# Feed-forward steps placed among the attention work, with samples handled in pairs

**Profile.** One profiled execution on the slowest core, in us unless ns is written; L12 is line 12 of the kernel. 1 busy time (PEld: TensorE's weight loads), 2 busy tenths in 40 slices (PEclk: granted clock), 3 DMA queues, 4 the chain that ended last, 5 costly groups with the idle time before them and its releaser, 6 DMA issues.

```text
span 431.4 us, 9573 instructions
## 1 busy us (share of the span) xinstructions
PE 416.9 (97%) x3526; PEld 346.5 (80%) x3526; DVE 294.7 (68%) x860; ACT 249.0 (58%) x498; POOL 172.0 (40%) x258
## 2 busy tenths in 40 slices
PE   7986999999999999999999999999999999999996
PEld 6976999989999999855669597697777766667786
DVE  0556789889898888745888356576388777666553
ACT  1243544466555654679765747737466777666662
POOL 2345533345666466730255042242235433444100
PEclk9999899999999999999999899999999999999999
DMA  7998699868999965866675240330521233332111
GB/s 215 238 236 184 148 250 224 189 163 179 192 195 208 199 174 116 157 189 136 155 90 153 39 129 2 74 74 0 74 58 39 53 74 74 87 74 64 44 32 59
DMA packets 80145, 54.40 MB, mean 126 GB/s; under 512 B 64355, under 2 KB 70348, under 8 KB 80003
## 3 DMA queue, kind: packets, MB, share of 16 engines
q1 hardware_dynamic: 80099, 53.80, 55.6%
HBM read 30.66 MB, written 7.94 MB: 89 GB/s over the span
## 4 chain that ended last, share of the span: by engine, by line
PE 89%; DMA 3%; ACT 2%; issue 2%; SPq 2%; DVE 1%; POOL 0%; DVEq 0%; ACTq 0%
PE bank L541 21%; PE bank L765 8%; PE bank L767 8%; PE bank L766 8%; PE bank L741 5%; PE bank L743 5%; PE bank L742 5%; PE bank L744 5%; PE bank L745 5%; PE bank L599 3%; PE bank L602 3%; PE bank L823 2%; DMA xt<-v 2%; PE bank L601 2%; PE bank L806 2%
## 5 line engine op out<-in xcount | busy, mean ns | idle before, releaser
L1389 DVE SCALAR_TENSOR_TENSOR glo<-g,up,ghi 128x512 f16<-128x512 f32 (+2 forms) x108 | 82.3, 768 | 65.8 <-ACT ghi L955 65.7
L946 ACT ACTIVATE g<-bank,b_sb,down 128x512 f32<-128x512 f32 (+2 forms) x108 | 81.0, 753 | 45.7 <-PE bank L745 45.6
L765 PE MATMUL bank<-w2hi,ghi 128*128 128x192 f16 (+2 forms) x414 | 101.9, 246 | 0.0
L766 PE MATMUL bank<-w2lo,ghi 128*128 128x192 f16 (+2 forms) x414 | 101.8, 246 | 0.0
L767 PE MATMUL bank<-w2hi,glo 128*128 128x192 f16 (+2 forms) x414 | 101.8, 246 | 0.0
L955 ACT ACTIVATE ghi<-g,up 128x512 f16<-128x512 f32 (+2 forms) x108 | 75.0, 699 | 0.0
L541 PE MATMUL bank<-wtok_sb,xa_sb 128*128 128x192 f32 x384 | 69.3, 331 | 1.4 <-DMA xa_sb<-in_xa 1.4
L541 PEld LDWEIGHTS bank<-wtok_sb,xa_sb 128*128 128x128 f32 x384 | 61.9, 191 | 1.8 <-DMA xa_sb<-in_xa 1.7
L1093 POOL TENSOR_TENSOR v<-x,v 128x512 f16<-128x512 f32 (+2 forms) x18 | 20.6, 1143 | 91.7 <-ACT v L918 91.7
L1078 POOL TENSOR_TENSOR v<-x,v 128x384 f16<-128x384 f32 x32 | 29.2, 912 | 57.0 <-ACT v L891 57.0
L599 PE MATMUL bank<-v,pp 128*128 128x193 f16 x160 | 37.3, 249 | 6.2 <-issue 4.6
(11 more groups left out here) (186 smaller groups left out, 857.0 us busy)
## 6 DMA issues: line engine op xcount, KB each, us to landing
xa_sb<-in_xa SPq DMA_DIRECT2D x32, 384.0 KB, 3.6
xb_sb<-in_xb SPq DMA_DIRECT2D x16, 384.0 KB, 5.1
out_ab<-h SPq DMA_DIRECT2D x15, 384.0 KB
aout_sb<-in_aout SPq DMA_DIRECT2D x5, 576.0 KB, 4.9
h<-in_txtb SPq DMA_DIRECT2D x16, 90.0 KB, 4.1
xt<-v SPq DMA_TRANSPOSE x82, 3.7
ain_sb<-in_ain SPq DMA_DIRECT2D x2, 576.0 KB, 5.4
ain_sb<-in_ain SPq DMA_DIRECT2D x3, 288.0 KB, 3.3
```

The costliest lines, as they stand in the source:

```text
L765: eng.matmul(out, hi, w2hi[:, q, :], start=(q == 0), stop=False)
L766: eng.matmul(out, hi, w2lo[:, q, :], start=False, stop=False)
L946: eng.activation(g32[:, u % 4, 0:N], ps_f1[u % 4][:, 0:N], ACT.Gelu, bias=b1_sb[:, q:q + 1], scale=down[:, 0:1]).then_inc(gelu_done, 1)
L1389: eng.scalar_tensor_tensor(glo[:, s % 2, q, 0:N], g32[:, u % 4, 0:N], up[:, 3:4], ghi[:, s % 2, q, 0:N], ALU.mult, ALU.subtract).then_inc( ...
```

**Starting point.**

| what | value |
|---|---|
| median of 3 runs | 431.7 us (431.31 to 432.51) |
| the profiled execution: its time, and its span | 433.18 us, 431.4 us |
| TensorE busy | 416.9 us (97%), 3526 matmuls |
| VectorE busy | 294.7 us (68%) |
| ScalarE busy | 249.0 us (58%) |
| GpSimd busy | 172.0 us (40%) |
| moved by DMA | 54.40 MB, mean 126 GB/s |
| chain that ended last | TensorE 89%, DMA 3% of the span |

**Task.**

```
h = patches(x) @ W + b                      # 32 samples, 196 rows of 192, inner size 768
h = concatenate([h, txt], axis=1)           # 77 more rows: 273 per sample
n = layernorm(h);  h = h + softmax(causal(n @ n.T / sqrt(192))) @ n
n = layernorm(h)
patch rows (all but the first 6 of a sample):
    h = h + gelu(n @ fc1.T + b1) @ fc2.T + b2              # 192 -> 768 -> 192
class rows (the first 6): unit-norm gate picks one of two routes;
    each route is one of 5 small networks 192 -> 768 -> 192 (atom_in, atom_out)
    h = h + chosen route * its probability
```

**Change tried.** The list of slots becomes a list of pairs of samples, p = -2 to 15. From pair 5 on, a pair also runs feed-forward step s = p - 5, so that 11 of the 18 steps lie among the attention work; the other 7 follow. The banks of PSUM are given out anew: one for the scores, one for `tokens_b`, one for `tokens_a` from sample 14 on, two for the first layer and one for the second while both kinds of work run. The gelu buffers `g32`, `ghi`, `glo` get memory of their own; `aout_sb` and `ain1_sb` now share memory with attention buffers and are loaded after attention. The sums of the last rows with themselves (`own_scores`, `own_values`) are spread over samples 6 to 16. The class work is placed at steps 12 to 18.

```diff
+LAG = 5
+NF = NP - LAG
+TWO_BANKS = 2 * LAG + 4
+CC_FIRST = 6
...
+        aout_sb = sb("aout_sb", [128, NATOM, KH, D], F32, bctx)
+        ain1_sb = sb("ain1_sb", [DH, NATOM, HID], F32, bctx)
...
-        ps_a, ps_b, ps_s, ps_o, ps_oc = [bank[0], bank[2]], [bank[1], bank[7]], [bank[3], bank[6]], bank[4], bank[5]
+        ps_a, ps_b, ps_s, ps_o, ps_oc = [bank[0], bank[7]], bank[1], bank[2], bank[3], bank[4]
...
-        ps_f1 = [bank[1], bank[7], bank[0], bank[2]]
-        ps_f2 = [bank[4], bank[5]]
+        ps_f1 = [bank[5], bank[6], bank[0], bank[2]]
+        ps_f2 = [bank[7], bank[1]]
...
+        def schedule(pair, step, mid_step):
+
+            for p in range(-2, NP):
+                pair(p)
+            for c in range(NF, last_step + 1):
+                step(c)
+                if c in mid_step:
+                    mid_step[c]()
...
+        def hidden_bank(u):
+
+            return ps_f1[u % 4 if u >= NF * KH else u % 2]
+
+        def first_bank(n):
+
+            return ps_a[n % 2 if n < TWO_BANKS else 0]
```

The sync engine's queue:

```diff
+            def pair(p):
+                s = p - LAG
+                store_last_rows(2 * p - 2)
+                store_last_rows(2 * p - 1)
+                if p > 0 and p % 4 == 0:
+                    store_class_rows(p // 4 - 1)
+                load_first(2 * p + 6)
+                turn(2 * p + 2)
+                load_first(2 * p + 7)
+                load_second(p + 3)
+                turn(2 * p + 3)
+                if p in late_loads:
+                    late_loads[p]()
+                if p >= 0 and p % 2 == 0 and p // 2 + 2 < NB // 4:
+                    load_text(p // 2 + 2)
+                store_rows(s - 2)
+                turn2(s + 1)
...
+            def load_at_once():
+                load_classes()
+                load_rows_c()
+                load_aout(0, NATOM)
+
+            schedule(pair, step, {NF: load_at_once, last_step: class_out})
```

`load_classes` now also loads `ain1`, all of `ain2` and the biases. TensorE:

```diff
+                else:
+                    tokens_a(a + 4)
+                    tokens_b(p + 2)
+                    scores(a)
+                    if b + 4 < NB:
+                        tokens_a(b + 4)
                     else:
+                        fc2_half(s - 1, 0)
+                    scores(b)
+                    values(a)
+                    first_layer(s, 0)
+                    first_layer(s, 1)
+                    values(b)
+                    if b + 4 < NB:
+                        fc2_half(s - 1, 0)
+                    first_layer(s, 2)
+                    first_layer(s, 3)
+                    fc2_half(s - 1, 1)
+                    first_layer(s, 4)
+                    first_layer(s, 5)
...
+                if u >= NF * KH + 4:
                     eng.wait_ge(gelu_done, u - 3)
+                elif u >= NF * KH + 2:
+                    eng.wait_ge(ha_ready, NB)
+                    eng.wait_ge(p_exp, 2 * NB)
+                elif after(u, 2):
+                    eng.wait_ge(gelu_done, u - 1)
...
+            def fc2_half(s, half):
...
+                if s < NF - 1:
+                    if s or half:
+                        eng.wait_ge(y_ready, 4 * s + 2 * half)
...
+            schedule(pair, step,
+                     {NF + 2: turn_classes, NF + 3: lambda: class_hidden(0, 3), NF + 4: lambda: class_hidden(3, NATOM),
+                      NF + 5: lambda: class_outputs(0), NF + 6: lambda: class_outputs(1), NF + 7: classes_back})
```

ScalarE, pairs 5 to 15 (in pair 4: `weights(0)`, `high_rows(0)`, `weights(1)` before the last `keep_last_rows`):

```diff
+                exponents(a)
+                high_parts(a + 2)
+                exponents(b)
+                keep_last_rows(a)
+                gelus(s, 0, 2)
+                keep_last_rows(b)
+                high_parts(b + 2)
+                if s == 0:
+                    weights(2)
+                    weights(3)
+                gelus(s, 2, 4)
+                high_rows(s + 1)
+                gelus(s, 4, KH)
```

VectorE, pairs 5 to 15, and the class pieces:

```diff
+                    outputs(s - 2, 1)
+                    low_gelu(s - 1, 4)
+                    normalise(a + 2)
+                    first_tile(a + 4)
+                    low_gelu(s - 1, 5)
+                    second_tile(a + 4)
+                    second_tile(b + 4)
+                    normalise(b + 2)
+                    low_probs(a)
+                    first_tile(b + 4)
+                    aggregate(a + 4)
+                    aggregate(b + 4)
+                    low_probs(b)
+                    add_attention(a)
+                    own_low_probs(a)
+                    moments(s + 2)
+                    low_gelu(s, 0)
+                    add_attention(b)
+                    low_gelu(s, 1)
+                    normalise2(s + 2)
+                    outputs(s - 1, 0)
+                    low_gelu(s, 2)
+                    low_gelu(s, 3)
...
+            schedule(pair, step,
+                     {NF + 1: rows_and_sums, NF + 2: columns_and_rows, NF + 3: class_squares, NF + 4: class_gates,
+                      NF + 7: classes_sum})
```

More of the change, by code:

```diff
@@ L74, in valid, with own_score_of, own_value_of @@
     return 0 <= n < last
+def own_score_of(n):
+    g = (n - CC_FIRST) // 2
+    return g if n % 2 == 0 and 0 <= g < NC else None
+def own_value_of(n):
+    return own_score_of(n - 2)
 def after(n, least):
@@ L424, in load_weights, with load_aout @@
                     eng.dma_start(b2_sb[:, :], b2).then_inc(ld_fc2, 16)
[L426 to L440, removed]
+            def load_aout(first, last):
+                for a in range(first, last):
+                    eng.dma_start(aout_sb[:, a], aout[:, a]).then_inc(ld_aout, 16)
             def turn2(s):
@@ new lines, in load_ain1, with load_class_biases, load_first @@
+            def load_ain1(a, b):
+                eng.dma_start(ain1_sb[:, a:b, :], ain1[:, a:b, :]).then_inc(ld_ain[0], 16)
+            def load_class_biases():
+                for dst, src in ((abin_sb[:, :, :], abin), (about1_sb[:, :], about1), (about2_sb[:, :], about2)):
+                    eng.dma_start(dst, src).then_inc(ld_ain[0], 16)
+            def load_first(n):
+                if not 4 <= n < NB:
+                    return
+                eng.wait_ge(toka_done, n - 3)
+                eng.dma_start(xa_sb[:, n % 4], xa[n]).then_inc(ld_xa[n % 4], 16)
@@ new lines, in load_second, with store_last_rows @@
+            def load_second(n):
+                if not 2 <= n < NP:
+                    return
+                eng.wait_ge(tokb_done, n - 1)
+                eng.dma_start(xb_sb[:, n % 2], xb[n]).then_inc(ld_xb[n % 2], 16)
+            def store_last_rows(i):
+                if not valid(i, NB):
+                    return
+                eng.wait_ge(oc_kept, i + 1)
+                eng.dma_start(attn_c[i * MC:(i + 1) * MC].rearrange("p r d -> (p r) d"),
+                              ac[:, i % 2, :]).then_inc(st_ac[i % 2], 16)
@@ new lines, in store_class_rows, with store_rows @@
+            def store_class_rows(g):
+                eng.wait_ge(attn_added, 16 * (g + 1))
+                eng.dma_start(rows_cls[:, 8 * g:8 * g + 8, :], h[0:NCLS, 16 * g:16 * g + 15:2, :]).then_inc(st_cls[g], 16)
+            def store_rows(s):
+                if not valid(s, last_step):
+                    return
+                n, m = tiles(s)
+                if s < N_STEP - 1:
+                    eng.wait_ge(y_ready, tiles_before(s) + n)
+                    eng.dma_start(out_ab[s], rows_some(s, 0, 4)).then_inc(st_out, 16)
+                    return
+                for first in range(0, n, 2):
+                    last = min(first + 2, n)
+                    eng.wait_ge(y_ready, tiles_before(s) + last)
+                    g = 4 * (s - N_STEP)
+                    dst = out_c[0:m, g + first:g + last, :] if s >= N_STEP else out_ab[s, :, first:last]
+                    eng.dma_start(dst, rows_some(s, first, last)).then_inc(st_out, 16)
@@ L504, in step @@
             def step(c):
[L505 to L520 removed]
+                turn2(c + 1)
+                if c == NF:
+                    store_rows(c - 2)
+                store_rows(c - 1)
             def class_out():
@@ L534, in _ @@
             for _ in range(WARM_UP):
-                warm = eng.transpose(ps_s[1][:, 0:64].bitcast(F16), ident[:, :], ident[:, :])
+                warm = eng.transpose(bank[7][:, 0:64].bitcast(F16), ident[:, :], ident[:, :])
             warm.then_inc(warmed, 1)
@@ L557, in tokens_a, with tokens_b @@
                 if after(n, 2):
-                    eng.wait_ge(ha_ready, n - 1)
-                patch_products(ps_a[n % 2], xa_sb[:, b]).then_inc(toka_done, 1)
-            def tokens_b(n, first, last):
+                    eng.wait_ge(ha_ready, n - 1 if n < TWO_BANKS else n)
+                patch_products(first_bank(n), xa_sb[:, b]).then_inc(toka_done, 1)
+            def tokens_b(n):
                 b = n % 2
@@ L565, in tokens_b @@
                     return
[L566 to L572, removed]
+                eng.wait_ge(ld_xb[b], (n // 2 + 1) * 16)
+                if after(n, 1):
+                    eng.wait_ge(hb_ready, 2 * n)
```

(269 more changed lines are left out.)

271 lines of the change are left out of this document (101 added, 170 removed).

**After the run.** The edit cost 20.5% of the run time.

| | before | after |
|---|---|---|
| median | 431.5 us (4 runs, 430.68 to 432.51) | 522.1 us (4 runs, 518.58 to 523.38) |
| ratio | 1 | 1.205 (95% interval 1.201 to 1.210) |
| the profiled execution: time, span | 433.18, 431.4 us | 523.38, 521.6 us |
| mean granted clock | 0.992 | 0.928 |
| TensorE busy | 416.9 us (97%) | 436.9 us (84%) |

The change makes the kernel 90 us slower. The number of matmuls is the same (3526). First the page of the kernel after: engines, slices, the granted clock and the DMA rates, with the two groups of TensorE that now have idle time before them.

What follows compares the result with a forecast made beforehand. TensorE was taken as the limit nearly everywhere, so only its waits could change: 431.7 - 10 - 2 + 6 + 16 + 3 = 444.7, rounded to 445 us, 8 times in 10 between 423 and 462.

Steps and rivals of the forecast that it cites:

- The largest single wait: After step 11: 7.0 MB of class loads at once take 29 us, the transpose for step 13 queues behind; stall about 16 us.
- The mixed pairs: Eleven pairs with attention and feed-forward: second layer's shared bank waits for VectorE's queued additions; 0.5 us a pair, 6 lost.
- ScalarE's table switches: In mixed pairs Exp and Gelu alternate: two switches of 1.28 us a pair, 28 us of ScalarE, mostly hidden behind TensorE work.
- The opening: Near the start: reordering may win an estimated 2 us of the 14.5 us in which TensorE is not busy.
- weight scaling and the late class results: Weight scaling squeezed into two pairs and class results moved to the very end: 3 us lost.
- The seam: From last token products (176.0 us) to dense feed-forward (198.9): some 12 us of TensorE work in 23, so about 10 us won.

**Why the prediction was right in direction and far too low.**

The forecast was 445 us (423 to 462); the kernel took 522.1 us, outside the range. The direction and the largest single wait were right; nearly every size was too small, the gain was not there, and one cost was missing from the sum. The cause of the 90 us is waiting of TensorE, 69 us more than before, and a lower clock, 17 us more. Two causes of about the same size make most of it: one wait of 32.5 us for a transpose behind the class loads, and 27 us of waits in the pairs that hold both kinds of work, most of them for the one bank of the second layer. The opening adds 12 us.

- **The largest single wait** comes from loading all class operands at once. The forecast had the transpose for step 13 queue behind 7.0 MB of loads, and TensorE wait 16 us. It waited 32.5 us. With the loads in five portions the wait was 7.5 us and the time 501.9 us, so 20 us of the 90 were won back by that; with VectorE's wait for the stored sums of the last rows moved one step later instead, it stayed 525.3 us with a wait of 33.6 us. Both numbers of this term failed: 29 us of transfer less one step of 12.5. In the trace the loads began only at 386.8 us, since the sync engine first stored the last outputs and waited for the stored class rows (383.4 to 386.6), and TensorE ran out of work at 391.4, 4.6 us later and not 12.5. From the first load to the landing of the transpose it was 37.1 us, 8 more than the 29; 37.1 less 4.6 is 32.5. That the queue serves a later transpose after the earlier loads is what the trace shows: it landed 1.3 us behind the last load, and 17.9 us after its issue, with the DMA engines full, against a median of 2.6 us. The Trainium skill, page "DMA: Bandwidth & Descriptors", section "Queues, rings and completion order", says that SP owns one row of rings and that each DMA engine takes a row's descriptors in ring order; by that rule, the trace agrees.
- **The mixed pairs** were forecast at 0.5 us each, 6 us in all. This term was the most mis-sized: the eleven pairs hold 27 us of waiting, 15.8 of them in ten waits for the second layer's bank, and 8.8 us of the lower clock's cost. In the trace TensorE waited 1.1 to 1.7 us in the second layer of the middle pairs, and about 6 us in each of pairs 14 and 15, which have no token products to cover the chain. The forecast named the right chain, the shared bank emptied by VectorE behind moments, normalisation and gelu parts, and mis-sized it. With the loads in portions and only the order of two VectorE calls changed, 501.9 became 486.0 us (the ratio to before fell from 1.154 to 1.124, 13 us of the kernel before's time). ScalarE's table switches, the other half of this step, were rightly taken as mostly hidden: with none of them left in these pairs the time was 497.3 us, not clearly below 501.9.
- **The clock** was the missing term. The mean granted clock fell from 0.992 to 0.928, and the products that ran at the lower level cost 20.6 us instead of 3.3: 17 of the 90 us. The hole has little part in it: the clock was low in it and for the first 6 us behind it, which cost 2.8 us. The clock was low again after shorter waits, 4.2 us before pair 5 and 8.8 in pairs 5 to 15; when the bank was emptied first and the waits of pairs 14 and 15 shrank, it stayed up there. But 4.9 us fall in and behind the products of the class networks, before which TensorE had not waited since the hole. The kernel before runs two networks at a time, and the clock's fall there costs it 1.6 us; this one runs three and then two. Whether the larger group makes the stretch longer was not tried.
- **The opening** was forecast 2 us shorter, and weight scaling and the late class results together 3 us longer. The waits between 25 us and pair 5 are some 12 us longer than before; one wait of 3.3 us stands before the weights' peaks, and in pair 5 one of 4.0 us for the gelu that follows the last weight scaling. One part was tried: adding attention ahead of the one-off work in pairs 0 to 2 moved the waits to ScalarE and gave 483.6 for 486.0 us, which is not told apart. The rest of the opening was not tried. At the end, from the first layer of step 17 on, the kernel takes 20.7 us for 12.3 before; 5.1 of them are products of the class outputs that were done earlier before, so some 3 us are new, as forecast for the late class results alone.
- **The seam** was forecast to give 10 us, since the 23 us from the last tokens (176.0) to dense feed-forward work (198.9) were read as holding some 12 us of TensorE's work. That step failed in its reading: the chain of waits runs through other engines there, but TensorE works beside it, busy for 21.1 of the 23 us:

```profile
176.00:199.00 23.00, 21.14 (x165) 13.76 (x165) 13.44 (x33) 16.97 (x32) 9.62 (x13) 1.00 0.71 168
```

By the distances of the products only 2.6 us of that stretch are waiting, and only 12.4 us of the whole kernel before. So about 10 us were never to be had at the seam, and reordering could win at most some 16 us in all (12.4 of waiting and 3.3 of the lower clock). What stands in its place after, pairs 14 and 15, takes 26 us each for some 17 us of products.

What stays open: with the loads in portions and the bank emptied first, 486 us is still 54 us over before. In the profiled executions, 52 us apart, waiting accounts for 35 (47.6 less 12.4 us) and the lower clock for 13 (16.6 less 3.3). How much the mixing costs by itself is not shown: with spread loads and the steps kept apart from attention the kernel took 497.8 us, about as much as mixed, but with 23.0 us of waits for transposes whose rows the kernel before had prepared a step earlier. How much of the mixed kernel's loss comes from this shorter lead was not isolated.

**What to carry to other kernels.**

When loads move because their memory is now shared, look at what small, urgent transfer is issued behind them in the same queue, and count its head start from the trace's issue times, not from the step's name. Before a gain is forecast from a chain of waits that runs through other engines, read the busy time of the limiting engine in the same stretch: here it was 21.1 of 23 us, and there was next to nothing to win. Where two kinds of work are mixed to fill one engine, the engine that empties a shared bank should do that first and its preparatory work after. A stall of TensorE can cost the products after it as well (behind the hole they ran 0.43 us apart instead of 0.22 for 5.7 us), so a sum of stalls alone can come out too low.

**What the runs showed of the hardware.**

- A table load of ScalarE took 1.28 us, and the Gelu behind it started at once (228.54 and 1.28 make 229.82; it started at 229.84). The Trainium skill, page "ScalarE: Activation LUTs", section "What ACT_TABLE_LOAD costs", gives about 1283 ns for the load, which the trace confirms, and 1380 ns more for a drain, about 2.66 us a switch. No such time shows here; the measured 1.28 us decides.
- The load of Exp's table ran ahead of the wait for the scores: it began at 221.22 us, and the exponent at 224.11 after 1.61 us of idle time. Here the switch in front of the wait cost nothing.
- With the DMA engines full (share 1.06, 226 GB/s), issuing itself became slow on the sync engine: the transpose occupied its queue 13.64 us, where the median of the 18 feed-forward transposes is 1.43 us.
- TensorE's clock fell to its lower level in a stretch in which TensorE was busy all the time: granted 0.50 from 457 to 467 us, busy 10.00 of 10 us, after 96x64 products in float32 one behind the other since 453.1 us; before it the clock was 0.99 to 1.00 from 430 us on. The products at this level were 0.43 us apart where they had been 0.22.
